# The last cell as a sum of turned parts, other orders on GpSimd and VectorE, and the second attention's residual summed in PSUM

## The edit

Four things are altered. (1) The last cell isn't formed in row layout: its two parts, kept and entered, are turned on TensorE each by itself, and VectorE adds the turned parts, half of the one and the other, into xo_cT. (2) GpSimd chooses x ahead of the keys' power; VectorE scales the first two key tiles behind the statistics of the third norm and the last one behind the norm; the job of the cell's turn stands before the third key product, the second key product a place later. (3) The queries' product of the second attention and its squares come before the product of the turned queries. (4) Xo with its bias enters the PSUM bank of the second attention's output product through the identity; the last norm reads its sum from PSUM and Xo is copied from there. One of the matmuls that fill the wait for that norm is left out, and several PSUM banks are dealt out anew. The additions to the list of semaphore names are cut.

```diff
--- before.py
+++ after.py
@@ -194,6 +194,7 @@
         gate_fi = sb("gate_fi", [S, 2 * D], F, early)
         gate_c = sb("gate_c", [S, D], F, early)
         kept = sb("kept", [S, D], F, early)
+        kept_half = inverse_t[:, 0:KD * S]
         entered = sb("entered", [S, D], F, early)
         early.close()
 
...
...
@@ -281,8 +282,8 @@
                 first = [[("k", 1, 3)], [("xt", 2), ("v", 2, 0), ("wo", 0)], [("q", 2, 0)], [("v", 2, 1)]]
                 second = [[], [("k", 2, 0), ("k", 2, 1)], [("xc", 0)], [("gfi", 0), ("ot", 1)]]
             elif b == NB - 1:
-                first = [[], [("kv", 0), ("wo", b - 1)], [("kv", 1)], [("gfi", b - 1), ("ot", b)]]
-                second = [[("k", b, 2), ("k", b, 3)], [("gc", b - 2), ("v", b, 2)], [("xc", b - 1)], []]
+                first = [[], [("kv", 0), ("wo", b - 1)], [], [("gfi", b - 1), ("ot", b)]]
+                second = [[("k", b, 2), ("k", b, 3)], [("gc", b - 2), ("v", b, 2), ("kv", 1)], [("xc", b - 1)], []]
             else:
                 even = b % 2 == 0
                 first = [[], [("q", b, 1) if even else ("xt", n), ("v", b, 2), ("wo", b - 1)], [("k", n, 0), ("k", n, 1)], [("v", n, 1)]]
@@ -296,7 +297,7 @@
 
         BEFORE0 = [("xt", 0), ("k", 0, 0), ("q0", 0, 0)]
         FIRST0 = [("q0", 0, 1), ("k", 0, 1)]
-        AFTER0 = [("gc", NB - 2), ("wo", NB - 1), ("kv", 2)] + [(n, NB - 1) for n in ("cl", "x1", "gfi", "gc", "xo")]
+        AFTER0 = [("gc", NB - 2), ("wo", NB - 1), ("cl", NB - 1), ("kv", 2)] + [(n, NB - 1) for n in ("x1", "gfi", "gc", "xo")]
 
         def left_by(key):
             if key[0] == "v":
@@ -305,15 +306,16 @@
                 return "dve"
             return "act" if key[0] in ("ot", "gfi", "gc", "kv", "xo") else "both"
 
-        J1 = Jobs([bank[i] for i in (4, 5, 0, 7, 6)], [bank[1], bank[6], bank[0]], [bank[i] for i in (2, 6, 3, 1, 2, 4, 5, 3)],
+        J1 = Jobs([bank[i] for i in (4, 5, 0, 7, 6)], [bank[1], bank[6], bank[0]], [bank[i] for i in (2, 6, 1, 3, 2, 4, 5, 3)],
                   [(key, left_by(key)) for key in BEFORE0 + FIRST0 + [k for p in range(HEADS0 // 2) for i in range(2) for k in around0(p, i)] + AFTER0], {"xc": bank[7]})
+        KEPT = bank[1]
         SBANK = [bank[2], bank[3], bank[4], bank[5]]
 
         SB1 = [bank[2], bank[3], bank[0], bank[1]]
-        PB1 = [bank[4], bank[5], bank[6], bank[2]]
+        PB1 = [bank[4], bank[5], bank[2], bank[3]]
         ZT, YT = [bank[5], bank[7]], [bank[1], bank[3]]
         KB1 = [bank[0][:, 0:D], bank[0][:, D:2 * D], bank[1][:, 0:D]]
-        OB1, WB1, IB1 = [bank[3], bank[0]], bank[1], bank[7]
+        OB1, WB1, IB1 = [bank[0], bank[1]], bank[6], bank[7]
 
         GATE, UP, HT, TOTAL = [bank[4], bank[5]], [bank[6], bank[7]], [bank[0], bank[1]], bank[3]
 
@@ -519,9 +521,9 @@
                     pool.tensor_scalar(maskb[:, 0:L], mask8[:, :], BIG, -BIG, ALU.mult, ALU.add).then_inc(mask_set, 1)
             power1(NB - 1)
             choose_t(NB - 1)
+            choose_x(NB - 1)
             pool.wait_ge(kss, 1)
             power(rk[:, :], ssk[:, :], LT * H1).then_inc(rkd, 1)
-            choose_x(NB - 1)
 
             pool.wait_ge(st2, 1)
             power(RS[:, 2, 0:1], MV[:, 2, 0, 1:2], 1).then_inc(rs2, 1)
@@ -775,13 +777,19 @@
                 beside(key)
                 if key == ("x1", NB - 1):
                     half_gates("gc", range(KD, 2 * KD), "cl", True)
+                if key == ("xo", NB - 1):
+                    pe.wait_ge(kept_set, 1)
+                    pe.wait_ge(normed, NB + 1)
+                    turn_rows(KEPT, kept, KD).then_inc(kept_t, 1)
 
 
             hx = bank[2][0:S, 0:D]
             emptied(("xo", NB - 1))
             pe.wait_ge(wo_raw, KD)
-            for k in range(KD):
-                pe.matmul(hx, xo_cT[:, k, :], WFO[:, k, :], start=k == 0, stop=False)
+            pe.matmul(hx, xo_cT[:, 0, :], WFO[:, 0, :], start=True, stop=False)
+            pe.wait_ge(entered_set, 1)
+            turn_rows(bank[7], entered, KD).then_inc(entered_t, 1)
+            pe.matmul(hx, xo_cT[:, 1, :], WFO[:, 1, :], start=False, stop=False)
 
             def mask_to(h):
                 pe.matmul(SB1[h][0:S, 0:NK1], shareb[:, :], maskb[:, :], start=True, stop=False)
@@ -792,20 +800,20 @@
                     m = pe.matmul(dst, cval[:, k, i * 128:(i + 1) * 128], Wctx[:, k, I1:2 * I1], start=k == 0, stop=k == KD - 1)
                 m.then_inc(vcd, 1)
 
-            pe.wait_ge(normed, NB + 1)
-            pe.wait_ge(celld, NB + 1)
-            turn_rows(bank[7], cell2, KD).then_inc(cell_t, 1)
             pe.wait_ge(cell_e, 1)
             for k in range(KD, 2 * KD):
                 m = pe.matmul(hx, xo_cT[:, k, :], WFO[:, k, :], start=False, stop=k == 2 * KD - 1)
             m.then_inc(hx_done, 1)
             context_values(0)
             context_values(1)
-            for i in range(LT):
+            def turn_keys(i):
                 pe.wait_ge(knd, i + 1)
                 for k in range(KD):
                     m = pe.transpose(KB1[i][:, k * 128:(k + 1) * 128], kraw[:, i, k * 128:(k + 1) * 128], ident[:, :])
                 m.then_inc(ktd, 1)
+
+            for i in range(2):
+                turn_keys(i)
 
             def turn_to(dsts, src):
 
@@ -820,6 +828,7 @@
             pe.wait_ge(mask_set, 3)
             mask_to(0)
             mask_to(1)
+            turn_keys(2)
             pe.wait_ge(zt_v, 1)
             pe.wait_ge(zt_a, 1)
 
@@ -830,11 +839,11 @@
 
             pe.wait_ge(vc_a, 1)
             of_latents(bank[4], I1).then_inc(qkd, 1)
+            of_latents(bank[7], 0).then_inc(qkd, 1)
             for i in range(KD):
                 for k in range(KD):
                     m = pe.matmul(bank[6][:, i * S:(i + 1) * S], Wlat[:, k, i * 128:(i + 1) * 128], zT[:, k, :], start=k == 0, stop=k == KD - 1)
             m.then_inc(qtd, 1)
-            of_latents(bank[7], 0).then_inc(qkd, 1)
 
             def score1(h, lo, n):
                 o = DH * (h % 2)
@@ -855,6 +864,9 @@
                 score1(h, LP, S).then_inc(scored1, 1)
             context_values(2)
             of_latents(bank[7][:, I1:2 * I1], 2 * I1).then_inc(vd, 1)
+            pe.wait_ge(biased, 1)
+            pe.wait_ge(qt_a, 1)
+            pe.matmul(WB1[0:S, 0:D], ident[0:S, 0:S], Xo[:, :], start=True, stop=False)
             for h in range(H1):
                 pe.wait_ge(expd1, h + 1)
                 for i in range(4):
@@ -874,7 +886,7 @@
 
             def out1(c):
                 pe.wait_ge(ot_v, c + 1)
-                return pe.matmul(WB1[0:S, 0:D], o1T[:, c, :], Wo1[:, c, :], start=c == 0, stop=c == 1)
+                return pe.matmul(WB1[0:S, 0:D], o1T[:, c, :], Wo1[:, c, :], start=False, stop=c == 1)
 
             pe.wait_ge(pt1_v, 1)
             pe.wait_ge(pt1_a, 1)
@@ -887,7 +899,7 @@
             values1(1, range(4))
             out1(0)
             out1(1).then_inc(wod1, 1)
-            keep_warm(3, bank[6])
+            keep_warm(2, bank[2])
 
             pe.wait_ge(y3d, 1)
             turn_to(YT, zN).then_inc(ytd, 1)
@@ -1115,17 +1127,13 @@
                 act.wait_ge(normed, NB + i)
                 copy(oTh[:, (NB - 1) % 2, 2 * i:2 * i + 2, :], chunks(oT0[:, i * 2 * S:(i + 1) * 2 * S], 2)).then_inc(oth, 1)
             for key in AFTER0:
-                if key != ("kv", LT - 1):
-                    beside(key)
-                if key == ("cl", NB - 1):
-                    beside(("kv", LT - 1))
+                beside(key)
+                if key == ("kv", LT - 1):
                     weights_high(2)
                 if key == ("x1", NB - 1):
                     weights_high(3)
             weights_high(4)
 
-            act.wait_ge(cell_t, 1)
-            copy(xo_cT[:, KD:2 * KD, :], chunks(bank[7][:, 0:KD * S], KD)).then_inc(cell_e, 1)
             act.wait_ge(hx_done, 1)
             act.activation(th[:, :], bank[2][0:S, 0:D], ACT.Tanh, scale=0.5).then_inc(thd, 1)
 
@@ -1139,10 +1147,10 @@
                 copy(kT1[:, :, i * 128:(i + 1) * 128], chunks(KB1[i], KD)).then_inc(kt_a, 1)
             act.wait_ge(qkd, 1)
             act.activation(sqs[:, 0:I1], bank[4][0:S, 0:I1], ACT.Square).then_inc(sqd, 1)
+            act.wait_ge(qkd, 2)
+            act.activation(sqs[:, I1:2 * I1], bank[7][0:S, 0:I1], ACT.Square).then_inc(sqd, 1)
             act.wait_ge(qtd, 1)
             act.activation(qT1[:, :, :], chunks(bank[6][:, 0:KD * S], KD), ACT.Identity, scale=qk_gain[:, 0:1]).then_inc(qt_a, 1)
-            act.wait_ge(qkd, 2)
-            act.activation(sqs[:, I1:2 * I1], bank[7][0:S, 0:I1], ACT.Square).then_inc(sqd, 1)
             act.wait_ge(qktd, 1)
             copy(kT1[:, :, LP:NK1], chunks(bank[4][:, I1:I1 + KD * S], KD)).then_inc(kt_a, 1)
 
@@ -1483,23 +1491,36 @@
                 beside(key)
                 if key == ("x1", NB - 1):
                     weights_low(2)
-            new_cell(NB - 1)
-            dve.wait_ge(rkd, 1)
-            view = kraw.rearrange("p t (h d) -> p t h d", d=DH)
```

(38 more changed lines are left out.)

## The program it belongs to

```python
x = x + tanh(g_xattn[0]) * attention0(layernorm(x), ctx)          # 8 heads of 64, softmax, @ Wo + bo
x = x + tanh(g_ffn[0])   * recurrent(layernorm(x))
x = x + tanh(g_xattn[1]) * attention1(ctx, latents=layernorm(x), mask)
x = x + tanh(g_ffn[1])   * moe(x)                                # 32 experts of 128, top 4, and a shared one

def recurrent(x):          # scanned over the first axis (the 8 batches), elementwise per token
    c = in_c
    for xt in x:
        f, i = sigmoid(xt @ wf.T + c @ uf.T + bf), sigmoid(xt @ wi.T + c @ ui.T + bi)
        g = tanh(xt @ wc.T + c @ uc.T + bc)
        c = f * c + i * g
    return tanh(x @ wo.T + c_final @ uo.T + bo)

def attention1(ctx, latents, mask):      # 4 heads of 64
    xn, ln = layernorm(ctx) * gx + bx, layernorm(latents) * gl + bl
    q = ln @ Wq.T
    k, v = split(concat([xn @ Wkv.T, ln @ Wlkv.T]))
    attn = softmax(where(mask, rmsnorm(q) * 64**-0.5 @ rmsnorm(k).T, -max))
    return (attn @ v) @ Wo.T + bo
```

## Baseline

| | |
|---|---|
| time, median of 3 runs | 270.21 us (269.98 to 270.46) |
| the profiled execution's own time | 270.18 us |
| its span | 268.3 us on the slowest core (267.5 to 268.3) |
| granted TensorE clock | 1.0 on the cores of both dies |
| TensorE matmul busy | 254.5 us, 95% |
| VectorE busy | 188.2 us, 70% |
| ScalarE busy | 142.8 us, 53% |
| GpSimd busy | 66.8 us, 25% |
| the chain that ended last | TensorE 81%, VectorE 9%, ScalarE 4%, issue 3%, GpSimd 2% |

### Profiler output for the unedited kernel

The page is one execution under the profiler, slowest core; times in us unless marked ns, Lnnn a source line. Parts: engine busy times, 40 slices in busy tenths (PEclk is TensorE's granted clock), DMA queues, the critical chain, the costliest instruction groups (busy, mean ns, idle before and its releaser), DMA issues.

```text
span 268.3 us, 5156 instructions; the slowest of 8 cores (267.5 to 268.3 us)
## 1 busy us (share of the span) xinstructions
PE 254.5 (95%) x1902; PEld 204.1 (76%) x1902; DVE 188.2 (70%) x447; ACT 142.8 (53%) x351; POOL 66.8 (25%) x77
## 2 busy tenths in 40 slices
PE   5899998899999999999999999999987999999995
PEld 2468896689978988888787988887865557777774
DVE  5498888657977874985876596484876857867540
ACT  2285765953755674376175656554544616574720
POOL 2046562701600520250071032042392100000000
PEclk9999999999999999999999999999999999999999
DMA  6999990010001002000000000019830394683200
GB/s 147 293 255 353 318 300 33 0 58 2 0 3 56 1 2 55 4 0 2 0 2 1 1 2 2 0 24 310 248 125 2 89 318 144 181 289 86 73 0 15
DMA packets 6480, 25.46 MB, mean 95 GB/s; under 512 B 1096, under 2 KB 2008, under 8 KB 5176
## 3 DMA queue, kind: packets, MB, share of 16 engines
q1 hardware_dynamic: 6456, 25.14, 30.6%
HBM read 25.04 MB, written 0.10 MB: 94 GB/s over the span
## 4 chain that ended last, share of the span: by engine, by line
PE 81%; DVE 9%; ACT 4%; issue 3%; POOL 2%; DVEq 0%; POOLq 0%; ACTq 0%
PE bank L550 14%; PE bank L552 12%; PE bank L551 12%; PE bank L573 7%; PE bank L594 6%; PE bank L929 6%; PE bank L561 5%; PE bank L739 3%; PE bank L600 2%; PE bank L685 2%; PE bank L684 2%; PE bank L672 1%; PE bank L673 1%; POOL rk L410 1%; PE bank L920 1%
## 5 line engine op out<-in xcount | busy, mean ns | idle before, releaser
L994 ACT ACTIVATE P<-bank,nmax 100x361 f32<-100x361 f32 x64 | 35.4, 565 | 31.9 <-DVE nmax L1256 31.8
L410 POOL TENSOR_TENSOR RS<-MV,nhalf 100x1 f32<-100x1 f32 x18 | 10.1, 560 | 117.3 <-DVE MV L1210 74.7
L1256 DVE TENSOR_REDUCE nmax<-bank 100x1 f32<-100x361 f32 x64 | 29.7, 525 | 3.3 <-PE bank L594 3.2
L1262 DVE COPY PT<-bank 128x300 f32<-128x300 f32 x32 | 14.8, 462 | 18.3 <-PE bank L561 18.2
L1368 DVE TENSOR_TENSOR wL<-w_raw,wH 128x1024 fp32r<-128x1024 f32 x18 | 21.8, 1238 | 7.7 <-ACT wH L970 7.7
L561 PE MATMUL bank<-ident,P 100*128 100x100 f32 x192 | 22.0, 249 | 0.1
L561 PEld LDWEIGHTS bank<-ident,P 100*128 100x128 f32 x192 | 19.2, 140 | 1.8 <-ACT P L994 0.3
L1221 DVE TENSOR_TENSOR kT0L<-bank,kT0H 128x362 fp32r<-128x362 f32 x32 | 16.2, 530 | 6.0 <-ACT kT0H L970 5.8
L970 ACT ACTIVATE wH<-w_raw 128x1024 fp32r<-128x1024 f32 x18 | 18.5, 1060 | 0.0
L550 PE MATMUL bank<-WgH,xcH 128*100 128x256 f32 (+1 forms) x52 | 18.4, 353 | 0.0
L573 PE MATMUL bank<-PT,v 128*64 128x100 f32 (+1 forms) x384 | 18.4, 251 | 0.0
(11 more groups left out here) (270 smaller groups left out, 701.3 us busy)
## 6 DMA issues: line engine op xcount, KB each, us to landing
w_raw<-in_wmoe SPq DMA_DIRECT2D x5, 1536.0 KB, 8.0
w_raw<-in_wmoe SPq DMA_DIRECT2D x4, 1024.0 KB, 9.2
cT<-in_ctx_t SPq DMA_DIRECT2D x8, 362.0 KB, 6.5
w_raw<-in_wmoe SPq DMA_DIRECT2D x4, 512.0 KB, 4.5
Wg_raw<-in_wgate SPq DMA_DIRECT2D x1, 1536.0 KB, 13.8
w_raw<-in_w SPq DMA_DIRECT2D x4, 256.0 KB, 6.3
Wlat<-in_wlat SPq DMA_DIRECT2D x1, 768.0 KB, 9.5
X<-in_x SPq DMA_DIRECT2D x1, 672.0 KB, 10.8
```

The costliest lines, as they stand in the source:

```text
L994: act.activation(P[:, g % QUAD, 0:L], SBANK[g % QUAD][0:S, 0:L], ACT.Exp, bias=nmax[:, g:g + 1], accum_out=esum[:, g:g + 1]).then_inc(expd, 1)
L1256: dve.tensor_reduce(nmax[:, g:g + 1], SBANK[g % QUAD][0:S, 0:L], AX.X, ALU.max, negate=True).then_inc(maxed, 1)
```

## A guess before measuring

Short steps of other engines bound the stretch before 221 us, TensorE alone the rest, so savings reach the end: 0.7 + 0.4 + 0.2 - 0.15 - 0.35 + 0.15 + 0.46 = 1.4 us, giving 268.8 us, range 268.1 to 269.6.

## Timing with the edit

The kernel needs nearly the same time, 0.48% less.

The changed kernel takes 269.25 us (median of 6 runs, 268.94 to 269.41) against 270.24 us before (269.94 to 270.72) in the same comparison: a ratio of 0.9952, with an interval of 0.9928 to 0.9975. That is 0.99 us less (by the interval 0.7 to 1.9), where 1.4 was forecast; 269.25 lies inside the range that was given. Every ratio in this document leaves out the executions in the chip's slow state. The profiled execution took 269.01 us, with a span of 267.2 us, and its TensorE clock was granted in full (0.999 to 1.0) on every core. TensorE is busy 254.2 us of it (95%), VectorE 188.4, ScalarE 142.4, GpSimd 66.1.

What follows compares the result with a forecast made beforehand.

Steps and rivals of the forecast that it cites:

- Xo's addition would no longer wait for GpSimd: Before Xo's addition on VectorE: with the choice of x ahead of the keys' power, 0.7 us of waiting goes.
- the turned parts: Last cell: turning kept and entered apart drops the 0.43 us cell sum, VectorE's sum replacing a ScalarE copy; about 0.4 us.
- turning the cell ahead of the third key product: On TensorE, before the last gates: the cell's earlier turn starts them about 0.2 us earlier.
- the two scalings in the hole: VectorE's hole before the third norm, 0.75 us wide: two key scalings fill 0.86 us, a loss of 0.1 to 0.2.
- the third scaling: Between the norm and zT: the last key scaling, 0.43 us, stands with the bias addition, a loss of about 0.35 us.
- the queries' new order: Before the second attention's scores: squares taken before qT, and the nearer sum of squares, give back 0.1 to 0.2 us.
- the sum in PSUM: At the end, second attention's sum in PSUM: the 0.42 us addition and its link leave the chain, gain 0.46 us.
- The slower side that was named: Choice of x stretches beside VectorE's weight split, keys' power delays scalings and norm's power some 2 us: 270.9 us; slower 0.03.

## Looking back

### Why the prediction was right in its direction and 0.4 us too high in its gain

The forecast was 268.8 us, the time 269.25 against 270.24: a gain of 0.99 us in place of 1.4. The main cause of the gain is three pieces of chain taken away: the wait of Xo's addition for GpSimd (0.55 us in the trace), the cell's sum and copy (0.33 us), and the last sum ahead of the last norm (0.33 us); a further 0.19 us came ahead of the last gates' tanh. Of that, 0.48 us was given back, most of it (0.34) because the key scalings were laid beside the norm's power on GpSimd. The run times alone leave the gain between 0.7 and 1.9 us; the sizes of the pieces come from the traces, where all eight cores agree within 0.02 us.

**That Xo's addition would no longer wait for GpSimd, for 0.7 us: right in its effect, 0.55 us, wrong in its cause.** The prediction took it that the choice of x was late because it stood behind the keys' power. With the power put first again and all else kept, the kernel took 269.38 us against 269.25 (ratios to the kernel before of 0.9955 and 0.9952), and the addition ended only 0.17 us later behind the tanh. With the scalings moved and the power left first in the old kernel, that wait fell by 0.52 us (1.56 to 1.04). The step that failed is the reading of the choice's duration as its own. It took 3.04 us because VectorE scaled keys and split weights beside it, and 2.13 us with the power ahead of it but no scalings beside it. The 0.15 us short of 0.7 is the link between the engines: even with the choice long ready, the addition starts 0.15 us behind the end of the tanh. With the choice moved and nothing else, VectorE waited for the power instead, and TensorE's clock fell behind that wait on five of eight cores: 272.30 us against 270.56.

**That the turned parts would take 0.4 us from the chain: right, 0.33 us against the old kernel.** Against a changed kernel with the cell formed in row layout it is 0.61 us in the trace (3.80 to 3.19); that kernel took 269.81 us, and by the ratios to the kernel before (0.9969 and 0.9952) it is 0.46 us slower. There the cell's sum in SBUF ran beside the early choice and took 0.84 us in place of 0.43. With the early choice and without the turned parts this piece is longer than in the kernel before (3.80 against 3.52).

**That turning the cell ahead of the third key product would bring 0.2 us: 0.19 us in the trace.** It was not run by itself, and the cause is read from the traces only. The last gates' first products begin 0.56 us earlier behind the residual's addition of the eighth batch (0.87 in place of 1.43 us). The products behind them need the normed rows of x, which come no earlier (2.51 us behind that addition in both), and these rows are turned only 0.24 us earlier (2.66 in place of 2.90).

**That the two scalings in the hole would cost 0.1 to 0.2 us, as 0.86 us of work in a hole of 0.75: mis-sized, and by another mechanism.** The two scalings took 0.75 us and ended 0.39 us ahead of GpSimd's power, which was what ended last. That power took 0.98 us in place of 0.57, and the norm started 0.34 us later behind Xo's addition. With two PSUM copies of the same 0.75 us in the scalings' place, the power took 0.54 us and the norm started 0.45 us earlier (1.97 to 1.52); that kernel, which leaves the scalings of two key tiles out, took 268.56 us. So the scalings cost 0.45 us here. Against the kernel before only 0.34 shows, as the hole itself is shorter (1.52 in place of 1.63 us) once the keys' power and not the choice of x comes ahead of the norm's power on GpSimd: choosing x first in the old kernel gives 1.52 too. Why is open. What costs is a VectorE instruction with two SBUF inputs beside GpSimd, not the time that VectorE is busy: beside a VectorE reduction with one SBUF input, a GpSimd multiply of 100x256 took 0.93 us, and 1.77 us where it began inside a weight split with two. The Trainium skill, SBUF — State Buffer, section "Who interferes with whom", says that such a VectorE instruction contends with a GpSimd instruction that reads SBUF, while one with at most one SBUF input, outside the two-port modes, doesn't. By that rule, the trace agrees: 0.98 us beside the scalings, 0.54 beside copies out of PSUM.

**That the third scaling would cost 0.35 us between the norm and zT (the normed rows, turned): 0.04 us.** zT also waits for TensorE to turn the normed rows, and under that wait a scaling and the bias addition nearly fit. The step that failed is that durations were added where the instructions start closer: 202.70, 203.03 and 203.37, a third of a microsecond apart. Another part of the change helps here: VectorE no longer waits for its bias addition to land before it takes zT. With the scalings moved in the old kernel and that wait kept, this piece grew by 0.15 us (0.96 to 1.11), and zT started 0.45 us behind the start of the bias addition and not 0.34.

**That the queries' new order would give back 0.1 to 0.2 us: it cost 0.10 us.** Their squares were early for nothing, since the first maximum waited 1.23 us for the scores, and the scores waited for the turned queries, now a product later. With the old order put back the stretch from zT to the first maximum fell from 6.13 to 6.04 us.

**That the sum in PSUM would bring 0.46 us: 0.33 us.** The addition left the chain in full (0.46 us from its start to that of the statistics), but the norm behind it now reads PSUM, and that step takes 0.54 us in place of 0.41. With the addition back in SBUF the stretch from the output product to the turn of the normed rows took 2.42 us in place of 2.10. The bias product on TensorE cost nothing: from the first maximum to the output product both kernels take 7.54 us. The Trainium skill, VectorE: DVE Perf Modes, section "The perf-mode tier table", gives a fp32 tensor_scalar twice the rate from SBUF and only the single rate from PSUM. An estimate by that page's rates and clock, for 256 elements at 0.96 GHz, is 128 cycles or 0.13 us more; the trace agrees, 0.544 against 0.411 us.

**The sum.** The terms as measured are 0.55 + 0.33 + 0.19 - 0.34 - 0.04 - 0.10 + 0.33 = 0.92 us, where 1.4 stood; 0.07 of the measured 0.99 us lies in no piece. The queries (0.25), the hole (0.19), the wait (0.15), the last sum (0.13), the turned parts (0.07) and the cell's turn (0.01) fell short of their terms by 0.80 together, and the third scaling came out 0.31 better. The slower side that was named, with the keys' power late by some 2 us, didn't occur: the power ended at 200.03 us, ahead of the statistics that end at 201.27. The choice of x did stretch beside VectorE's weight split, to 1.77 us for its first half, but it ended at 197.64, 2.3 us before the addition needed it.

### What to carry to other kernels

An instruction's duration in a trace is its own only where nothing ran beside it: before moving a GpSimd step that looks long, look at what VectorE reads at that time, and compare the same step where it runs by itself. A hole on VectorE in which it waits for GpSimd is no free place for work with two SBUF inputs, though it is one for a copy out of PSUM. When an instruction is taken off the chain by reading PSUM in the next one, price that next one from PSUM; and before making an operand ready earlier, see which of the operands comes last.

### What was not expected of the hardware

- GpSimd's one-column power was held up over two VectorE instructions in a row: it began at 201.35 us inside the first scaling and ended 0.39 us after the second had ended at 201.94, 0.98 us in all against 0.54 to 0.57. The two scalings overlap: 0.75 us for both, where one by itself takes 0.42.
- It goes the other way too: VectorE's cell sum took 0.84 us in place of 0.43 when it began inside a GpSimd addition.
- The keys' power, 128 by 12, took 2.31 us where it began (197.72 us) ahead of a weight split that ran inside it, and 3.16 us where it began inside a split. With the cell in rows it took 3.50 us, where it began inside the cell's sum and a split began 0.08 us before that sum ended. With the choice of x moved alone it took 2.37 us, where it began inside the entered part and the cell's sum began 0.04 us after that had ended. So in these rows a VectorE instruction that came behind the running one held the power up only where the two overlapped.
- TensorE's clock fell to 1.2 GHz on five cores of an execution and stayed at 2.4 GHz on three, with the same program and the same idle time of 1.93 to 1.95 us before; the cores whose clock fell span 0.3 to 1.8 us more than those that kept it.
